# A Mamba-2 layer with a mixture of experts: stores moved ahead in a queue, a sum of squares further back, gathers one more adding ahead

## The chip, the cores and the metric

The kernel runs on one core of a Trainium2 chip. Its engines work side by side, each from its own instruction queue: TensorE (PE in the profile; its weight loads PEld), VectorE (DVE), ScalarE (ACT), GpSimd (POOL), and SyncE (SP), which here only issues DMAs. They meet at semaphores: an instruction waits until a count is reached, and everything behind it on its engine waits with it. The metric is the device time of one execution in microseconds (us), the median of several. The kernel before takes 827.92 us, the median of 3 runs between 827.14 and 828.87.

## The reference

The input is 2048 tokens of 512 numbers. They are normalised, and the result feeds two branches, whose outputs are added to the input:

```python
xn = _layernorm(x, axis=-1)
x = x + mamba2(xn, ...) + moe(xn, ...)
```

The first branch is a Mamba-2 layer. A projection gives gate `z`, values `x`, state vectors `B` and `C`, and a time step for each of 16 heads; `x`, `B` and `C` pass a convolution over four tokens and a silu. A scan with decay follows, worked in chunks, and then a gate, a norm over the row's mean square, and a projection back:

```python
y = (Y_diag + Y_off) + x * D_skip
y = y * silu(z)
y = y * rsqrt(mean(y * y) + EPS) * norm_w
return y @ out_proj_w.T
```

The second branch scores 8 experts for each token, takes the best two, and adds their two-layer networks (512 to 192 to 512), weighted by a softmax over the two scores.

## The kernel before, in words

The tokens are worked in 16 tiles of 128, called t; two tiles make a group g, and c = t % 2 says which half of the group a tile is. In the body of tile t the engines work on the scan of tile t, on the in-projection of group g+1 (nine stages: four in an even tile, five in an odd one, on the tiles `pi`, `xs` and `zs`), in even tiles on the normalising and turning of group g+2 (`xin`, `xh` and its remainder `xl`), and on the end of tile t-1. Nothing plans the order: each engine's function writes its own instructions for all tiles, and semaphores do the rest.

The end of a tile goes over all engines. GpSimd adds and gates `y` (L516, L519). ScalarE squares it (L665), and GpSimd's `sums` folds eight blocks into one (L463 to L467). TensorE's `project` makes the output product into `po` (L1360), and then one more product adds the squares over the partitions (L1363, into a column of the bank `pk`). VectorE's `variance` reads that (L934), GpSimd's `factor` raises it to the power -1/2 (L472), and VectorE's `finish` multiplies, adds the residual `res` and writes `o` (L944). SP's `store` then sends `o` to memory, and `load_res` fetches the next residual into the same buffer.

SP issues its DMAs in the order in which they are written, and each waits in that queue for what it needs. In an even tile these are: the input of group g+2, the decay rows of tile t+1 spread over the partitions (`m`, L350), those of tile t (`e`, L355), the store of `o` (L365, waits for `finish`), the residual (L361), the normalised rows of group g+2 (L341), and the decay rows of group g+1 (L345). The rows stored by L341 are gathered by the experts later; but VectorE also waits for this store in `group_low` (L837), where it takes the remainder `xl` of the turned rows, and TensorE waits for `xl` before it makes the state product (L1465).

VectorE's order in the middle of a tile is: `variance`, `decayed(0)` (L1129), `finish`, in even tiles `group_low`, `decayed(1)`, `own(0)` (L1139, the tile's `y`), a stage, `own(1)`, then the adding of the state into `carry` (L1219). TensorE has: `project` and its sum of squares, in even tiles the turning of group g+2, the product `off(0)` (L1400), a stage, `off(1)`, `diag(0)` (L1407), the state product, `diag(1)`, the other stages, and the transposes of the next tile, which wait for the carry adding. GpSimd has `xdd` (L488), `sums`, `factor`, the decay of `carry` (L511), and the adding and gating of `y`.

In tiles 13 and 14 GpSimd also puts 32 columns of a routing table into memory (`put`, L479), and loads the table back (L506). VectorE makes the choice of experts for each expert tile (L1047 and on), and the expert weights are split into a high and a low part (`ew`).

After the scan come 39 expert tiles j (`J`). TensorE's body for j is: turn the gathered rows of j+2 (L1481), the down product of j-1 (L1511), the turning of the hidden values of j, the gate and up product of j+1 (L1498). ScalarE writes the result `yo` (L768). GpSimd gathers rows by the table into two buffers `xg` (L526), and adds results to the output in memory with an indirect DMA (L538). A gather waits until TensorE has turned what its buffer held; an adding waits for its result and for addings before it, for which SP watches. The loop before:

```python
for j in range(J + 1):
    if j + 3 < J:
        gather(j + 3)
    if j:
        add_rows(j - 1)
```

Of the kernel before, what the change touches and what calls it, by code (L numbers as in the profile page):

```python
# [30 lines left out]
G = T // 2  # L31
# [76 lines left out]
def block(nc, x, w_in, w_dtr, w_out, conv_w_in, conv_b_in, dt_bias, a_log, d_skip_in, norm_w_in, w_gu, w_down, ident_in,  # L108
          tri_in, row_in, tok_in, sel_in, tab_in, lag_in, out):
    with ExitStack() as ctx:  # L110
# [220 lines left out]
        def sync(sp):  # L331
# [31 lines left out]
            def store(t):  # L363
                sp.wait_ge(o_done, t + 1)
                sp.dma_start(out_t[t], o[:, :]).then_inc(o_out, 16)  # L365
# [29 lines left out]
            for t in range(T):  # L395
                g, c = t // 2, t % 2
                if c == 0 and g + 2 < G:
                    load_x(g + 2)
                if t + 1 < T:
                    load_decays(t + 1)  # L400
                if t:
                    load_decays2(t)
                    store(t - 1)
                    load_res(t)
                if c == 0 and g + 2 < G:
                    store_xn(g + 2)
                if c == 0 and g + 1 < G:
                    store_rows(g + 1)
                if t == T - 3:
                    sp.wait_ge(in_full, NP * (G - 1))  # L410
                    sp.dma_start(lag[:, :], lag_in).then_inc(lag_in_s, 16)
# [26 lines left out]
        def gpsimd(pool):  # L438
# [43 lines left out]
            for t in range(T):  # L482
# [13 lines left out]
                    put(0, 6)  # L496
                elif t == T - 2:
                    put(22, 26)
                if t:
                    factor(t - 1)  # L500
                if t == T - 3:
                    put(6, 10)
# [6 lines left out]
                pool.wait_ge(yoff, 2 * t + 2)  # L509
                need(pool, cadd, 2 * t)  # L510
                pool.tensor_tensor(carry[:, :, :, :], carry[:, :, :, :], heads(cd, c), ALU.mult).then_inc(cdec, 1)  # L511
                if t == T - 3:
                    put(10, 14)
                pool.wait_ge(yd, 2 * t + 2)
# [33 lines left out]
            sums(T - 1)  # L548
            factor(T - 1)
            gather(2)  # L550
            for j in range(J + 1):
                if j + 3 < J:
                    gather(j + 3)
                if j:
                    add_rows(j - 1)
            for i in range(2):
                pool.wait_ge(y_out[i], 16 * ((J + 1 - i) // 2))

# [233 lines left out]
        def vector(dve):  # L792
# [324 lines left out]
            for t in range(T):  # L1117
# [70 lines left out]
                    decayed(0)  # L1188
                if c == 0 and g + 1 < G:
                    decay_rows(g + 1)  # L1190
                if t:
                    variance(t - 1)
                if more:
                    decayed(0)
                if t:
                    finish(t - 1)
                if c == 1 and prepares:
                    time_steps(g + 2, 0, 2)
                if c == 0 and prepares:
                    group_low(g + 2)  # L1200
                decayed(1)
                own(0)
                for n in taken[2:3]:
                    stage(g + 1, n)
                if c == 1 and prepares:
                    time_steps(g + 2, 2, 5)
                own(1)
# [58 lines left out]
        def tensor(pe):  # L1266
# [84 lines left out]
            def project(t):  # L1351
                if t < T - 1:
                    pe.wait_ge(ygate, t + 1)
                need(pe, o_done, t)
                if t == 0:
                    pe.wait_ge(wo_done, XB)
                for b in range(XB):
                    if t == T - 1 and b % 4 == 0:
                        pe.wait_ge(last_gate, b // 4 + 1)
                    mm = pe.matmul(po[:, :], y[:, b, :], wo[:, b, :], start=b == 0, stop=b == XB - 1)  # L1360
                mm.then_inc(op, 1)
                pe.wait_ge(tree, 3 * t + 3)
                pe.matmul(pk_ss, ysq[:, 0, :], ones[:, :], start=True, stop=True).then_inc(ss, 1)  # L1363

# [20 lines left out]
            for t in range(T):  # L1385
# [62 lines left out]
                    off(0)  # L1448
                stages(2)
                off(1)  # L1450
                pe.wait_ge(m_done, t + 1)
                diag(0)
                if t == T - 1:
# [70 lines left out]
            def expert_of(j):  # L1524
                return pe.value_load(eidx[0:1, bass.ds(j, 1)], min_val=0, max_val=E - 1)
# [24 lines left out]
            turn(0, 0, 0)  # L1550
            turn(1, 1, 0)
            project(T - 1)
            gate_up(0, 0, expert_of(0))
            for j in range(9):
                body(j, j % 2, j // 2)
# [65 lines left out]
```

## Time and profile before

| | |
|---|---|
| median of 3 runs | 827.92 us |
| the profiled execution | 825.24 us |
| its span | 823.4 us |
| TensorE busy | 663.7 us (81%) |
| VectorE busy | 536.2 us (65%) |
| ScalarE busy | 372.9 us (45%) |
| GpSimd busy | 359.4 us (44%) |
| granted TensorE clock, mean | 0.931 of full |
| largest parts of the last chain | PE 33%, DVE 26%, issue 12%, DMA 12% |

The span runs from the first to the last recorded instruction; the execution's own time has 1.8 us around it. Busy shares are means over stretches that differ: the preparation (to about 80 us), the scan (to about 600 us), and the experts. So they are read by stretch, and within a stretch by what ended an engine's idle time, which the timeline gives in brackets behind an instruction. "Issue" and "remote" are times for which the trace names no releaser. Line numbers are those of the kernel before; in the changed kernel they are up to ten higher.

### The profile page before, as it was taken

What the parts mean: (1) busy time and instruction counts of PE and PEld (TensorE: products, weight loads), DVE (VectorE), ACT (ScalarE), POOL (GpSimd) and SP (SyncE); (2) the same over time, 40 slices, a digit from 0 to 9 for tenths busy, and PEclk for the clock granted to TensorE, in tenths of its full rate; (3) what the DMA queues carried; (4) which work ended last, traced back from release to release, by engine and by line L of the source; (5) the groups of instructions that cost most, each with busy time, mean ns of one, the idle gap of its engine ahead of it and who ended that gap; (6) DMA issues with size and microseconds to landing.
All of it is one profiled execution on the core that took longest, in us unless ns stands there. A gap on an engine that the chain in (4) does not pass through costs nothing.

```text
span 823.4 us, 12621 instructions
## 1 busy us (share of the span) xinstructions
PE 663.7 (81%) x4157; PEld 535.9 (65%) x4158; DVE 536.2 (65%) x1097; ACT 372.9 (45%) x786; POOL 359.4 (44%) x258
## 2 busy tenths in 40 slices
PE   4773999899799799889979988651667898888992
PEld 4673877668578478567767775530436787777771
DVE  5973979679778778787977986606665533333330
ACT  3638664464454653735545545061215443333331
POOL 1322425334345243434343343886354554555542
PEclk9997999999999899999999999776888999999996
DMA  8432302313213122220331130562154556666553
GB/s 267 182 119 101 105 26 103 117 39 103 81 58 120 53 77 92 87 79 26 103 129 58 47 104 1 185 206 54 52 173 88 105 103 112 104 113 112 104 95 46
DMA packets 32996, 80.91 MB, mean 98 GB/s; under 512 B 5842, under 2 KB 10962, under 8 KB 30770
## 3 DMA queue, kind: packets, MB, share of 16 engines
q1 hardware_dynamic: 21522, 52.75, 19.1%
q0 software_dynamic: 10144, 21.62, 14.6%
q10 hardware_dynamic: 1280, 5.90, 2.2%
q8 instruction: 29, 0.48, 0.2%
q14 instruction: 21, 0.17, 0.1%
HBM read 60.42 MB, written 19.86 MB: 98 GB/s over the span
## 4 chain that ended last, share of the span: by engine, by line
PE 33%; DVE 26%; issue 12%; DMA 12%; POOL 8%; ACT 5%; SPq 1%; another core or an unknown queue 1%; DVEq 0%; ACTq 0%; POOLq 0%
PE pi L1335 8%; DMA xg<-xn_d,tab 8%; PE po L1360 6%; PE pd L1511 4%; PE pg L1498 3%; PE py L1400 3%; DVE xs L912 3%; POOL tab_d L479 3%; DVE xs L900 3%; PE pxb L1465 2%; PE py L1407 2%; DMA xn_d<-xin 2%; DVE y L1139 2%; DVE zs L906 2%; PE px L1481 2%
## 5 line engine op out<-in xcount | busy, mean ns | idle before, releaser
L1335 PE MATMUL pi<-xh,whl 128*128 128x256 f32 x1152 | 170.0, 291 | 5.4 <-DVE zs L906 3.8
L1335 PEld LDWEIGHTS pi<-xh,whl 128*128 128x128 f32 x1152 | 151.3, 195 | 9.8 <-issue 9.8
L900 DVE SCALAR_TENSOR_TENSOR xs<-raw,conv_w,xs 128x256 f32<-128x256 f32 x240 | 116.5, 552 | 12.9 <-ACT xs L625 12.9
L1360 PE MATMUL po<-wo,y 128*128 128x512 f32 x256 | 115.0, 602 | 4.1 <-issue 4.1
L538 POOL DMA_INDIRECT out<-yo,tab x39 | 61.8, 1585 | 80.3 <-ACT yo L768 69.0
L1335 PE MATMUL pi<-xl,whl 128*128 128x256 f32 x576 | 93.3, 285 | 0.0
L1360 PEld LDWEIGHTS po<-wo,y 128*128 128x128 f32 x256 | 48.3, 194 | 59.0 <-issue 58.8
L1335 PEld LDWEIGHTS pi<-xl,whl 128*128 128x128 f32 x576 | 80.3, 192 | 0.0
L647 ACT ACTIVATE m<-m,cs_tok 128x128 f32<-128x128 f32 x256 | 79.4, 388 | 0.5
L628 ACT ACTIVATE zs<-pi 128x512 f32<-128x512 f32 x32 | 19.1, 598 | 113.8 <-PE pi L1335 113.8
L516 POOL TENSOR_TENSOR y<-y,e 128x1024 f32<-128x1024 f32 x15 | 35.8, 2383 | 73.1 <-DVE y L1139 73.1
L1498 PE MATMUL pg<-ew,xgh 128*128 x312 | 67.1, 359 | 0.5 <-DVE xgl L1239 0.5
L1498 PEld LDWEIGHTS pg<-ew,xgh 128*128 128x128 f32 x312 | 55.0, 195 | 0.8 <-issue 0.8
L463 POOL TENSOR_TENSOR ysq<-ysq 128x512 f32<-128x512 f32 x16 | 28.0, 1747 | 61.2 <-ACT ysq L665 55.1
L488 POOL TENSOR_TENSOR xdd<-xdt,dec 128x1024 f32<-128x1024 f32 x15 | 29.1, 1938 | 57.2 <-DVE xdt L1157 57.2
L1465 PE MATMUL pxb<-xdd,btok 128*128 128x512 f32 x60 | 38.1, 769 | 19.5 <-DVE xl L837 19.5
L1170 DVE TENSOR_TENSOR m<-m,cbm 128x2048 f32<-128x2048 f32 x16 | 50.8, 3174 | 0.9
L526 POOL DMA_INDIRECT xg<-xn_d,tab x39 | 42.2, 1082 | 19.8 <-PE px L1481 11.4
L511 POOL TENSOR_TENSOR carry<-carry,cd 128x1024 f32<-128x1024 f32 x15 | 29.0, 1935 | 45.9 <-PE py L1400 45.9
L1511 PE MATMUL pd<-ew,hh 96*128 x156 | 45.9, 415 | 1.4 <-DVE hl L1253 1.4
L1407 PEld LDWEIGHTS py<-m,xdt 128*64 128x64 f32 x512 | 30.2, 147 | 24.1 <-DVE y L1139 14.0
L1139 DVE SCALAR_TENSOR_TENSOR y<-xs,d_skip,py 128x128 f32<-128x128 f32 x128 | 35.8, 342 | 14.8 <-remote 8.8
(192 smaller groups left out, 1231.1 us busy)
## 6 DMA issues: line engine op xcount, KB each, us to landing
m<-cs_d SPq DMA_DIRECT2D x16, 1024.0 KB, 4.7
e<-cs_d SPq DMA_DIRECT2D x32, 256.0 KB
w_as_read<-in_w_in SPq DMA_DIRECT2D x9, 512.0 KB, 8.2
res<-in_x SPq DMA_DIRECT2D x16, 256.0 KB
out<-o SPq DMA_DIRECT2D x16, 256.0 KB
ew<-in_w_gu ACTq DMA_DIRECT2D x5, 768.0 KB, 4.8
xin<-in_x SPq DMA_DIRECT2D x6, 512.0 KB, 3.5
xn_d<-xin SPq DMA_DIRECT2D x6, 512.0 KB, 3.8
```

What stands on the lines that cost most here:

```text
L526: pool.indirect_dma_start(xg[j % 2][:, :], None, xn_d, bass.IndirectOffsetOnAxis(ap=tab[:, j, 0:1].bitcast(U32), axis=0)).then_inc(xg_in[j ...
L538: pool.indirect_dma_start(out, bass.IndirectOffsetOnAxis(ap=tab[:, j, 0:1].bitcast(U32), axis=0), yo[j % 2][:, :], None, compute_op=ALU.ad ...
L647: act.activation(m[c][:, hd, :], m[c][:, hd, :], ACT.Relu, bias=cs_tok[:, t % RING, hd:hd + 1], scale=-1.0).then_inc(seg, 1)
L900: dve.scalar_tensor_tensor(out=xs[par][:, b, :], in0=raw[:, b, k:k + GT], scalar=conv_w[:, b, k:k + 1], in1=xs[par][:, b, :], op0=ALU.mult ...
L1139: ins = dve.scalar_tensor_tensor(out=y[:, b, :], in0=xs[par][:, b, tok], scalar=d_skip[:, b:b + 1], in1=py[1][:, b - 4 * half, :], op0=ALU ...
L1170: dve.tensor_tensor(m[c][:, :, :], m[c][:, :, :], cbm[:, :].unsqueeze(1).broadcast_to([P, HEADS, P]), ALU.mult).then_inc(m_done, 1)
L1335: mm = pe.matmul(bank[:, hf, :], whl[:, n, lo, k, hf * P:(hf + 1) * P], xx[:, k, :], start=k3 == 0, stop=k3 == 11)
L1360: mm = pe.matmul(po[:, :], y[:, b, :], wo[:, b, :], start=b == 0, stop=b == XB - 1)
L1407: mm = pe.matmul(py[1][a * HD:(a + 1) * HD, b, :], xdt[:, 4 * half + b, a, :], m[c][:, a * XB + 4 * half + b, :], start=True, stop=True)
L1465: mm = pe.matmul(pxb[half][:, :, :].rearrange("p b l -> p (b l)"), btok[:, :], xdd[:, 4 * half:4 * half + 4, :, :].rearrange("p b a d -> p ...
L1498: mm = pe.matmul(pg[par][:, 0:2 * F], xx[par][:, k, :], of(ww, e, k), start=n == 0, stop=n == 11)
L1511: mm = pe.matmul(pd[par][:, :], xx[par][:, k, :], of(ww, e, k), start=n == 0, stop=n == 5)
```

## The change

Three things move; no instruction is added or taken away.

The first is on SP. In even tiles the stores of the normalised rows and of the decay rows now come before the store of `o` and the load of `res`. SP's queue in tile 10, where `xin_113` is the input buffer of group 7; before:

```order
L334 DMA xin_113<-in_x 128x2x512
L350 DMA m_100<-cs_d 128x2048
L355 DMA e_107<-cs_d 64x1024 x2
L365 DMA out<-o 128x512
L361 DMA res<-in_x 128x512
L341 DMA xn_d<-xin_113 128x2x512
L345 DMA cs_d<-rt 32x128
```

and now:

```order
L334 DMA xin_113<-in_x 128x2x512
L350 DMA m_100<-cs_d 128x2048
L355 DMA e_107<-cs_d 64x1024 x2
L341 DMA xn_d<-xin_113 128x2x512
L345 DMA cs_d<-rt 32x128
L365 DMA out<-o 128x512
L361 DMA res<-in_x 128x512
```

`xn_d` and `cs_d` have moved up by two places, ahead of the store that waits for `o`.

The second is the end of a tile. TensorE's product over the squares moves from `project` to behind `off(1)`; VectorE's `variance` moves behind `decayed(1)` and `finish` behind the stage that follows `own(0)`; GpSimd's `factor` moves behind the decay of `carry`, except in the last tile. In tile 14 this passes more than the one instruction. GpSimd's queue there, from the end of `sums` to the adding of `y`, where `rstdy` is the factor and `tab_d` the table; before:

```order
L467 TENSOR_TENSOR ysq<-ysq 128x128
L479 DMA tab_d<-pairs,slot_row 4992x2 x4
L472 TENSOR_TENSOR rstdy<-var,nhalf 128x1
L479 DMA tab_d<-pairs,slot_row 4992x2 x6
L506 DMA tab<-tab_d 128x78
L511 TENSOR_TENSOR carry<-carry,cd_79 128x1024
L516 TENSOR_TENSOR y<-y,e_107 128x1024
```

and now:

```order
L468 TENSOR_TENSOR ysq<-ysq 128x128
L480 DMA tab_d<-pairs,slot_row 4992x2 x10
L507 DMA tab<-tab_d 128x78
L512 TENSOR_TENSOR carry<-carry,cd_79 128x1024
L473 TENSOR_TENSOR rstdy<-var,nhalf 128x1
L519 TENSOR_TENSOR y<-y,e_107 128x1024
```

The factor has moved behind six more stores of the table, the load of the table and the decay of `carry`.

The third is in the expert loop: a gather comes ahead of one more adding. GpSimd's queue where the loop begins, with `xg_154` and `xg_155` the two gather buffers, and `yo_162` and `yo_163` the two result buffers; before:

```order
L472 TENSOR_TENSOR rstdy<-var,nhalf 128x1
L526 DMA xg_154<-xn_d,tab 128x512
L526 DMA xg_155<-xn_d,tab 128x512
L526 DMA xg_154<-xn_d,tab 128x512
L538 DMA out<-yo_162,tab 2304x512
L526 DMA xg_155<-xn_d,tab 128x512
L538 DMA out<-yo_163,tab 2304x512
```

and now:

```order
L473 TENSOR_TENSOR rstdy<-var,nhalf 128x1
L529 DMA xg_154<-xn_d,tab 128x512
L529 DMA xg_155<-xn_d,tab 128x512
L529 DMA xg_154<-xn_d,tab 128x512
L529 DMA xg_155<-xn_d,tab 128x512
L541 DMA out<-yo_162,tab 2304x512
L529 DMA xg_154<-xn_d,tab 128x512
L541 DMA out<-yo_163,tab 2304x512
```

The first adding now has four gathers behind the last factor ahead of it, not three, and so on through the loop.

The diff:

```diff
--- before.py
+++ after.py
@@ -400,12 +400,13 @@
                     load_decays(t + 1)
                 if t:
                     load_decays2(t)
-                    store(t - 1)
-                    load_res(t)
                 if c == 0 and g + 2 < G:
                     store_xn(g + 2)
                 if c == 0 and g + 1 < G:
                     store_rows(g + 1)
+                if t:
+                    store(t - 1)
+                    load_res(t)
                 if t == T - 3:
                     sp.wait_ge(in_full, NP * (G - 1))
                     sp.dma_start(lag[:, :], lag_in).then_inc(lag_in_s, 16)
@@ -496,7 +497,7 @@
                     put(0, 6)
                 elif t == T - 2:
                     put(22, 26)
-                if t:
+                if t == T - 1:
                     factor(t - 1)
                 if t == T - 3:
                     put(6, 10)
@@ -509,6 +510,8 @@
                 pool.wait_ge(yoff, 2 * t + 2)
                 need(pool, cadd, 2 * t)
                 pool.tensor_tensor(carry[:, :, :, :], carry[:, :, :, :], heads(cd, c), ALU.mult).then_inc(cdec, 1)
+                if t:
+                    factor(t - 1)
                 if t == T - 3:
                     put(10, 14)
                 pool.wait_ge(yd, 2 * t + 2)
@@ -548,11 +551,11 @@
             sums(T - 1)
             factor(T - 1)
             gather(2)
-            for j in range(J + 1):
+            for j in range(J + 2):
                 if j + 3 < J:
                     gather(j + 3)
-                if j:
-                    add_rows(j - 1)
+                if j >= 2:
+                    add_rows(j - 2)
             for i in range(2):
                 pool.wait_ge(y_out[i], 16 * ((J + 1 - i) // 2))
 
@@ -1188,20 +1191,20 @@
                     decayed(0)
                 if c == 0 and g + 1 < G:
                     decay_rows(g + 1)
-                if t:
-                    variance(t - 1)
                 if more:
                     decayed(0)
-                if t:
-                    finish(t - 1)
                 if c == 1 and prepares:
                     time_steps(g + 2, 0, 2)
                 if c == 0 and prepares:
                     group_low(g + 2)
                 decayed(1)
+                if t:
+                    variance(t - 1)
                 own(0)
                 for n in taken[2:3]:
                     stage(g + 1, n)
+                if t:
+                    finish(t - 1)
                 if c == 1 and prepares:
                     time_steps(g + 2, 2, 5)
                 own(1)
@@ -1359,6 +1362,8 @@
                         pe.wait_ge(last_gate, b // 4 + 1)
                     mm = pe.matmul(po[:, :], y[:, b, :], wo[:, b, :], start=b == 0, stop=b == XB - 1)
                 mm.then_inc(op, 1)
+
+            def squares(t):
                 pe.wait_ge(tree, 3 * t + 3)
                 pe.matmul(pk_ss, ysq[:, 0, :], ones[:, :], start=True, stop=True).then_inc(ss, 1)
 
@@ -1448,6 +1453,10 @@
                     off(0)
                 stages(2)
                 off(1)
+                if t:
+                    if c == 0 and g + 1 < G:
+                        pe.wait_ge(rows_copied, g + 2)
+                    squares(t - 1)
                 pe.wait_ge(m_done, t + 1)
                 diag(0)
                 if t == T - 1:
@@ -1550,6 +1559,7 @@
             turn(0, 0, 0)
             turn(1, 1, 0)
             project(T - 1)
+            squares(T - 1)
             gate_up(0, 0, expert_of(0))
             for j in range(9):
                 body(j, j % 2, j // 2)
```

## Rows read from the trace of the kernel before

**Rows 1.** Windows: stretch, length, busy us (instructions) of each engine, clock, DMA share, GB/s.

```profile
300.00:400.00 100.00, 92.69 (x632) 72.84 (x631) 81.06 (x171) 48.41 (x111) 39.86 (x27) 0.98 0.24 80
720.00:760.00 40.00, 35.16 (x197) 30.70 (x196) 15.14 (x34) 14.99 (x33) 21.65 (x17) 1.00 0.64 110
```

**Rows 2.** Waits, 150 to 540 us: engine, line, waited for: total, times, longest us.

```profile
DVE xl L837 <- DMA xn_d<-xin: 25.2, 5, 5.9
...
PE pxb L1465 <- DVE xl L837: 19.5, 5, 4.8
```

**Rows 3.** Timeline, tiles 8, 10: start, us, engine, line, op, out<-in, count, idle, releaser.

```profile
352.14 1.19 PE L1465 MATMUL pxb<-xdd,btok 128*128 128x512 f32 x1 [4.77 <-DVE xl L837]
...
401.30 1.00 DVE L827 TENSOR_SCALAR xin<-xin,ln 128x512 f32<-128x512 f32 x2 [0.51 <-POOL ln L446]
...
406.53 0.38 PE L1363 MATMUL pk<-ones,ysq 128*128 128x1 f32 x2 [1.33 <-POOL ysq L467]
...
409.07 1.04 ACT L595 CAST xh<-pxb 128x512 fp32r<-128x512 f32 x2
...
409.46 0.14 DVE L934 TENSOR_SCALAR var<-pk 128x1 f32<-128x1 f32 x1
...
410.26 0.75 DVE L944 SCALAR_TENSOR_TENSOR o<-po,rstdy,res 128x512 f32<-128x512 f32 x1
...
411.91 0.45 SPq L341 DMA_DIRECT2D xn_d<-xin  x1
...
415.72 1.29 DVE L837 TENSOR_TENSOR xl<-pxb,xh 128x512 fp32r<-128x512 f32 x2 [4.71 <-DMA xn_d<-xin]
...
417.16 3.38 PE L1465 MATMUL pxb<-xdd,btok 128*128 128x512 f32 x4 [3.58 <-DVE xl L837]
...
422.65 1.28 DVE L1219 TENSOR_TENSOR carry<-pxb,carry 128x512 f32<-128x512 f32 x2
```

**Rows 4.** Timeline, expert tiles.

```profile
651.20 0.60 PE L1481 MATMUL px<-ident,xg 128*128 128x128 f32 x4
...
714.69 0.65 PE L1481 MATMUL px<-ident,xg 128*128 128x128 f32 x4 [1.07 <-DMA xg<-xn_d,tab]
...
718.11 1.59 POOL L538 DMA_INDIRECT out<-yo,tab  x1 [2.80 <-ACT yo L768]
...
718.91 0.60 PE L1481 MATMUL px<-ident,xg 128*128 128x128 f32 x4
...
720.01 0.99 POOL L526 DMA_INDIRECT xg<-xn_d,tab  x1 [0.30 <-issue]
...
724.50 0.65 PE L1481 MATMUL px<-ident,xg 128*128 128x128 f32 x4 [1.28 <-DMA xg<-xn_d,tab]
...
796.37 0.66 PE L1481 MATMUL px<-ident,xg 128*128 128x128 f32 x4 [0.86 <-DMA xg<-xn_d,tab]
```

**Rows 5.** Timeline, odd tile 11.

```profile
446.07 1.93 POOL L511 TENSOR_TENSOR carry<-carry,cd 128x1024 f32<-128x1024 f32 x1 [3.99 <-PE py L1400]
...
446.95 1.98 PE L1465 MATMUL pxb<-xdd,btok 128*128 128x512 f32 x4
...
448.70 0.69 DVE L912 SCALAR_TENSOR_TENSOR xs<-tx,xs 128x512 f32<-128x512 f32 x1
```

**Rows 6.** Timeline, tiles 14 and 15.

```profile
549.24 0.59 PE L1363 MATMUL pk<-ones,ysq 128*128 128x1 f32 x2 [7.66 <-POOL ysq L467]
...
554.20 0.58 POOL L472 TENSOR_TENSOR rstdy<-var,nhalf 128x1 f32<-128x1 f32 x1
...
563.77 0.59 POOL L506 DMA_DIRECT2D tab<-tab_d  x1 [1.46 <-DMA tab_d<-pairs,slot_row]
...
563.90 1.12 DVE L1139 SCALAR_TENSOR_TENSOR y<-xs,d_skip,py 128x128 f32<-128x128 f32 x4 [6.09 <-remote]
...
564.38 1.94 POOL L511 TENSOR_TENSOR carry<-carry,cd 128x1024 f32<-128x1024 f32 x1
...
564.94 4.01 DVE L1047 TENSOR_TENSOR ecmp<-row,end 1x312 f32<-1x312 f32 x1
...
566.26 2.35 POOL L516 TENSOR_TENSOR y<-y,e 128x1024 f32<-128x1024 f32 x1
...
590.66 1.14 PE L1400 MATMUL py<-xs,carry 128*128 128x128 f32 x8
```

## The prediction

> **What bounds the kernel now.** I read the windows first, then the waits, then the timeline of one even tile, one odd tile, the two last tiles and a few expert tiles. In the scan (tiles 0 to 15, up to about 600 us) TensorE works 92.7 of every 100 us [rows 1]; in the expert stretch it works 35.16 of 40 us, so 12% is idle there although it is the only engine near its limit. The reader is to look for what ends those gaps.
>
> The waits name one in the scan [rows 2]: five times TensorE's state product (L1465) waits for VectorE's `xl`, 19.5 us in total, and `xl` in turn waits for the store of the normalised rows, 25.2 us. In the same even tiles the closing sum of squares (L1363) waits for GpSimd, 1.33 us in tile 10 [rows 3]. The timeline of even tile 10 shows why [rows 3]: the rows were normalised at 402.30, but SP issues their store at 411.91, 0.9 us after VectorE's `o` of the tile before, because the store of `o` stands ahead of it. `xl` could have run when its other half was cast, at 410.11; it runs at 415.72, and TensorE's L1465 at 417.16 after 3.58 us idle.
>
> In the expert stretch GpSimd issues, in turn, an adding and a gather. The turn at 714.69 frees a buffer 0.65 us later; the gather for it begins at 720.01, behind the adding of 718.11 that has waited 2.80 us for its result; and TensorE's turn at 724.50 waits 1.28 us for that gather [rows 4]. So the loop is: result, adding, gather, landing, turn.
>
> **The change part by part: even tiles 2, 4, 6, 8, 10.** The store of normalised rows moves ahead of the store of `o` on SP. It can go at 402.30 and lands well before 410, so VectorE's `xl` starts when the cast ends, 410.11 instead of 415.72: 5.6 us earlier [rows 3]. That is more than VectorE's idle 4.71, since `o` (0.75) and the variance no longer stand ahead. They come back later: variance 0.14 and `o` 0.75 now stand before the carry adding (L1219), and `y` must wait some 0.3 (estimate) for the products. So L1219 starts 5.6 - 0.9 - 0.3 = 4.4 us earlier. TensorE loses the waits of 1.33 and 3.58, and the state product, 3.38 after the idle, should take the 1.98 of the odd tile [rows 3, 5]: 6.3 us. Its next transposes need L1219, so the smaller number decides: 4.4 x 5 = 22 us. Bounds: 2.5 (what is late next is VectorE's conv and POOL's carry, hardly moved) and 5.0 (all that VectorE gains without the `y` wait, and a little): 12 to 25.
>
> SP also issues the decay rows earlier, which costs nothing; the store of `o` and the load of `res` issue some 7 us later (estimate), covered by the next use of either, a tile later, half of the 65.0 us from tile 8 to tile 10 [rows 3].
>
> **Odd tiles 1 to 11.** Nothing waits for normalised rows there, and the sum of squares is not waited for. What remains is the cost: `o`, which lay in a gap of VectorE, now stands behind the `xs` of 448.70, which ends at 449.39, and so before the second `y`, L1219 and the gate of the next group. Its factor on GpSimd now follows the carry: 446.07 + 1.93 + 0.58 = 448.6, so it is there in time, with 0.8 us to spare [rows 5, 6]. I take 0.75 x 6 = +4.5 us; bounds 0 (TensorE has its own work) and 1.5 x 6 = 9 (the carry late by as much). Tile 12 is even but has no rows to store: `o` there costs +1.0 likewise (0 to 2). The scan: -22 + 4.5 + 1.0 = -16.5 us.
>
> **Tiles 13 and 14: GpSimd's queue.** Here 32 small table stores stand in GpSimd's queue, and it works without a gap until the table is loaded at 563.77 [rows 6]. Before, the factor of tile 13 ran between them at 554.20, and `o` right after it. Now the factor stands behind the last stores, the table load and the carry: 564.38 + 1.94 = 566.3, factor to 566.9. VectorE's `o` waits for it, and behind `o` on VectorE stand the second `y`, the expert choice, the first weight parts and the carry adding. So `y` ends at 566.9 + 0.75 + 1.12 = 568.8, 3.8 us later than 565.0. GpSimd's `y` adding (566.26 before) waits for that: 2.5 us later. TensorE's 7.66 us wait for the squares, in front of two products and their multiplies [rows 6], goes, since the sum moves behind the second product, but what it frees ends in the same VectorE queue, so it gains nothing. I take +2.6, that of GpSimd's `y` adding, to which VectorE's `ecmp` seems tied: 4.01 us, ending 0.34 after that adding. Bounds 0 (VectorE is also late before, by a wait of 6.09 that the trace calls remote; it could fall into the new one, or come after it) and +6.
>
> The row says that a VectorE instruction of 312 numbers took 4.01 us while GpSimd worked on `carry` and `y` [rows 6]. The Trainium skill, "SBUF — State Buffer", section "SBUF: two separate sides", calls the port pair shared by VectorE and GpSimd an exclusive lock, held for a whole instruction by whichever starts first. By that rule `ecmp` again ends with GpSimd's adding, and the term is +2.6; without it 3.7 of the 4.01 would be saved and the term would be 3.8 - 3.7 = about 0. The trace agrees with the rule here.
>
> Tile 15: the variance now follows the second product (1.14) and the rest of a VectorE multiply [rows 6], so the factor, and behind it on GpSimd the first gather, issue some 1.6 us later (estimate). TensorE's first turn waits for it, the last projection stands behind the turn, and the closing sum behind that. +1.6, bounds 0 and 2.5. Together +4.2.
>
> **Expert stretch.** The gather for tile j+3 now stands ahead of the adding for j-2. It issues when the turn of j+1 ends, 0.65 us into the body, not after an adding that begins 3.4 us into it and takes 1.59. That is 4.6 us earlier (715.4 in place of 720.01), against a wait of 1.28, so the wait goes everywhere. What is left is a body without a wait: 714.69 to 718.91, 4.22 us. The 30 bodies between the turns at 651.20 and 796.37 take 145.17 us, 4.84 each; at 4.22 they take 126.6: -18.5 us [rows 4]. The idle share agrees: 12% of 4.84 is 0.59 [rows 1]. GpSimd needs 0.99 + 1.59 + two gaps of 0.3 = 3.2 us of the 4.22. The adding isn't held up, as TensorE's turn lies ahead of the down product in every body. What is late next is TensorE itself. Bounds: -9 (period 4.55, if results or landings stand in the way every second body) and -19.5. Bodies before 651 and after 796 gain nothing: there weight parts, and then the last results, set the pace.
>
> **The sum.** -16.5 + 4.2 - 18.5 = -30.8 against the profiled execution (825.24, span 823.4, some 1.8 around it), whose span is where all rows come from. It is 2.7 under the median of 827.92; I take the difference off the median: 797.1, so 797.
>
> **The rivals.** (a) The expert bodies gain half, because gathers and addings now share the queue more evenly and a landing comes late: -9.3 in place of -18.5, 806. For it: the DMA engines are busy 64% there already. Against: 7.7 us from issue to need (two bodies of 4.22 less the turn), where 4.5 were enough (720.01 to 724.50). (b) The scan gives its gain back: the factor behind the carry comes late in most tiles, and `o` holds VectorE 1.3 us in each of 13 tiles: +17, 814. For it: only 0.8 us to spare in odd tiles. Against: those 0.8 us are there, and in even tiles `xl` and more stand ahead of `o` as well. (c) More gain: `xs` after L1219 slips in between two GpSimd instructions, as short VectorE work can, and the lateness in tiles 13 to 15 is hidden: 5 x 1 + 4.2 more, 788. (d) Slower: the addings fall behind. Each stands behind a gather that waits for a turn. If a result is ready before the turn is through, every adding goes 0.99 + 0.3 us late; through the two result buffers ScalarE stops, and the body grows to 4.84 + 1.29: +38.7 in place of -18.5, 854. It decides once the turn ends later than 1.3 us before the result is written; now it ends 2.8 us before (3.42 - 0.65). (e) Nothing changes, because the gaps only move to other waits: 828.
>
> **How the numbers follow.** Forecast 60% (own range 790 to 805), (a) 13%, (b) 10%, (c) 10%, (d) 3%, (e) 4%. The range 787 to 812 holds the forecast, (a) and most of (c), 8 in 10. A measurement of this kernel can tell about 0.2%, 1.7 us, from no change. Faster: the forecast, (a), (b), (c): 93%. Of (e) three quarters count as the same, 3%; slower is (d) and the rest, 4%.
>
> **What would show it.** In the changed profile: SP's store of normalised rows within 1 us of their normalising; no wait of L1465 for `xl`; two successive tiles in some 61.5 us, where the state product (L1465) of tile 10 follows that of tile 8 after 65.0 (417.16 - 352.14); VectorE's `o` in tile 14 waiting some 10 us for its factor; expert bodies of 4.2 us with no wait for gathers. It is wrong if the carry adding isn't 4 us earlier in even tiles, if tile 14's `o` doesn't wait, or if the expert bodies stay above 4.5.

## The result

The changed kernel takes 781.47 us, the median of eight runs between 779.31 and 784.72; the kernel before took 827.11 beside it (eight runs, 825.43 to 828.87). The ratio is 0.9448, with a 95% interval of 0.9429 to 0.9467. The time lies 5.5 us below the range of the prediction. The profiled execution has a span of 779.7 us against 823.4, so 43.7 us have to be found.

The windows come first, as in [rows 1]: a stretch of the scan, and one of expert tiles.

```profile
273.00:372.00 99.00, 95.08 (x679) 77.14 (x676) 83.20 (x176) 50.80 (x114) 43.54 (x27) 1.00 0.27 94
696.00:736.00 40.00, 40.00 (x234) 36.74 (x232) 16.16 (x37) 17.81 (x39) 24.61 (x19) 1.00 0.70 128
```

TensorE is busy 96% of the scan window, where it was 92.7%, and all of the expert window, where it was 35.16 of 40 us. The waits of 150 to 540 us, the view of [rows 2], no longer hold a line in which the state product (now L1474) or `xl` (L840) waits. These stand there in their place:

```profile
ACT e L726 <- DMA e<-cs_d: 33.2, 11, 23.1
...
PE pxb L1427 <- DVE carry L1222: 11.7, 6, 6.7
...
PE pi L1338 <- DVE zs L909: 3.8, 5, 0.9
```

TensorE now waits for VectorE's carry adding (about 1.0 us in each even tile, 6.7 in tile 13) and `zs`. The first line is new and will matter: ScalarE waits 23.1 us, once, for a load of `e`.

To cut the span into pieces I took the transposes at a tile's start (L1422 before, L1427 after), in every tile; those of tiles 10, 11, 12 and 15 are shown. Timeline of the kernel before:

```profile
390.85 1.04 PE L1422 MATMUL pxb<-ident,xs 128*128 128x128 f32 x8
...
424.56 1.04 PE L1422 MATMUL pxb<-ident,xs 128*128 128x128 f32 x8
...
455.79 1.04 PE L1422 MATMUL pxb<-ident,xs 128*128 128x128 f32 x8
...
579.54 1.97 PE L1422 MATMUL pxb<-ident,xs 128*128 128x128 f32 x8 [19.78 <-DVE carry L1219]
```

and of the changed kernel:

```profile
367.21 1.03 PE L1427 MATMUL pxb<-ident,xs 128*128 128x128 f32 x8
...
396.79 1.09 PE L1427 MATMUL pxb<-ident,xs 128*128 128x128 f32 x8 [1.00 <-DVE carry L1222]
...
426.90 1.03 PE L1427 MATMUL pxb<-ident,xs 128*128 128x128 f32 x8
...
555.32 1.97 PE L1427 MATMUL pxb<-ident,xs 128*128 128x128 f32 x8 [24.79 <-DVE carry L1222]
```

| stretch | before | after | moved by | predicted |
|---|---|---|---|---|
| start to tile 2 | 127.19 | 128.94 | +1.75 | +0.75 |
| even tiles 2 to 10 (five) | 172.53 | 147.39 | -25.1 | -22 |
| odd tiles 3 to 11 (five) | 156.07 | 150.57 | -5.5 | +3.75 |
| tile 12 to the first table store | 52.18 | 51.61 | -0.6 | +1.0 |
| first table store to the table's load | 55.80 | 58.83 | +3.0 | 0 |
| table's load to the transposes of tile 15 | 15.77 | 17.98 | +2.2 | +2.6 |
| from there to the first gate and up product | 30.22 | 30.37 | +0.15 | +1.6 |
| expert tiles, to the end | 213.64 | 194.01 | -19.6 | -18.5 |

Even tiles took 33.7 to 35.5 us before and 29.4 to 29.6 after; odd tiles 31.2 and 30.1. The expert bodies between the turns of 8 and 38 take 4.19 us each: 125.64 in place of 145.17, by the turns at 626.74 and 752.38 (after) and [rows 4].

Even tile 10 in the timeline of the changed kernel, for [rows 3]:

```profile
379.53 0.38 SPq L341 DMA_DIRECT2D xn_d<-xin  x1
...
387.26 1.27 DVE L840 TENSOR_TENSOR xl<-pxb,xh 128x512 fp32r<-128x512 f32 x2
...
388.38 0.28 PE L1368 MATMUL pk<-ones,ysq 128*128 128x1 f32 x2
...
389.62 1.98 PE L1474 MATMUL pxb<-xdd,btok 128*128 128x512 f32 x4
...
395.45 1.28 DVE L1222 TENSOR_TENSOR carry<-pxb,carry 128x512 f32<-128x512 f32 x2
```

The store leaves as soon as the rows are normalised (378.50 to 379.50); `xl`, the sum of squares and the state product follow without idle time, and the state product takes 1.98 us.

### The profile page after: what moved, and what is told of

Its sections match the earlier page's. It is cut to its first block, busy times and chain, and to the rows that moved or that the text cites. A ratio compares the mean times of both kernels' runs of the same rounds, so it can differ in the third digit from the quotient of the medians.

```text
span 779.7 us, 12627 instructions
## 1 busy us (share of the span) xinstructions
PE 650.7 (83%) x4157; PEld 533.6 (68%) x4158; DVE 523.2 (67%) x1097; ACT 372.8 (48%) x786; POOL 359.8 (46%) x258
## 4 chain that ended last, share of the span: by engine, by line
PE 43%; DVE 34%; POOL 7%; issue 6%; DMA 4%; ACT 3%; SPq 0%; DVEq 0%; ACTq 0%; POOLq 0%
PE pg L1507 10%; PE pi L1338 9%; DVE xs L903 8%; PE pd L1520 7%; PE po L1363 6%; DVE y L1142 4%; POOL tab_d L480 3%; PE py L1405 3%; DVE step_acc L871 2%; PE px L1490 2%; POOL ln L447 2%; PE py L1412 2%; DVE carry L1222 2%; DVE xs L915 2%; DMA e<-cs_d 2%
## 5 line engine op out<-in xcount | busy, mean ns | idle before, releaser
L529 POOL DMA_INDIRECT xg<-xn_d,tab x39 | 40.5, 1039 | 26.5 <-PE px L1490 21.3
L1427 PE MATMUL pxb<-ident,xs 128*128 128x128 f32 x128 | 18.8, 295 | 36.8 <-DVE carry L1222 36.8
L1173 DVE TENSOR_TENSOR m<-m,cbm 128x2048 f32<-128x2048 f32 x16 | 47.8, 2986 | 0.9
L1132 DVE TENSOR_TENSOR e<-py,e 128x512 f32<-128x512 f32 x32 | 22.0, 686 | 37.0 <-PE py L1405 31.3
L1256 DVE TENSOR_TENSOR hl<-phs,hh 96x256 fp32r<-96x256 f32 x39 | 16.4, 421 | 43.4 <-ACT hh L783 43.4
```

The costliest lines, as they stand in the source:

```text
L529: pool.indirect_dma_start(xg[j % 2][:, :], None, xn_d, bass.IndirectOffsetOnAxis(ap=tab[:, j, 0:1].bitcast(U32), axis=0)).then_inc(xg_in[j ...
L1173: dve.tensor_tensor(m[c][:, :, :], m[c][:, :, :], cbm[:, :].unsqueeze(1).broadcast_to([P, HEADS, P]), ALU.mult).then_inc(m_done, 1)
```

## The experiments

Each kernel ran beside runs of the kernel before on the same chip; ratios are to those, with 95% intervals.

### The parts alone

**Only SyncE's order.** In the kernel before, `store(t - 1)` and `load_res(t)` are moved behind `store_xn` and `store_rows`, nothing else.

```diff
-                    store(t - 1)
-                    load_res(t)
                 if c == 0 and g + 2 < G:
                     store_xn(g + 2)
                 if c == 0 and g + 1 < G:
                     store_rows(g + 1)
+                if t:
+                    store(t - 1)
+                    load_res(t)
```

> The kernel before, with only SyncE's reorder: the stores of normalised rows and of decay rows ahead of the store of `o` and the load of `res`. Variance, finish, factor, squares and gathers stay. Theory S (the early store makes the scan's gain): the wait of TensorE's state product for VectorE's `xl` (19.5 us before) goes, the wait of 1.33 us for the squares stays, and odd tiles and tiles 13 to 15 stay as they are; even tiles lose about 4 us each, 20 to 24 us in all, so 803 to 808 us. Rival M (the later places of variance, finish and factor make the gain, the store alone only moves the wait): less than 8 us, above 819. Between them both parts are needed.

796.22 us, ratio 0.9629 (0.9591 to 0.9668): 29.4 us faster, more than either theory said. Tiles 2 to 11 take 297.20 us in its profile, no more than the 297.96 of the changed kernel: the early store alone makes the whole gain of the scan, in the odd tiles too. The waits of this kernel from 120 to 450 us show that the wait for the squares stays and no longer matters, as the carry adding is as late:

```profile
PE pk L1364 <- POOL ysq L468: 7.3, 6, 1.3
...
PE pxb L1423 <- DVE carry L1220: 1.7, 5, 0.3
```

**Only the gather loop**, shifted in the kernel before (`range(J + 2)`, `add_rows(j - 2)`), and **all but the gather loop**, put back in the changed kernel.

> The kernel before, with only the gather loop shifted by one adding. If the expert stretch's gain (19.5 us between the turns of 8 and 38) is the gather's alone: bodies of 4.19 us as in the changed kernel, scan as before, 807 to 809 us. If part of it came from elsewhere (the last projection without its closing sum, a first gather that lands otherwise), bodies stay above 4.4 and the time above 814 us.

> The changed kernel, with the gather loop as before. If the parts add up: bodies of 4.84 us again, 781.5 + 19.5 = 801 us. If the earlier scan also changes what the expert stretch does, the time is off 801 by more than 3 us.

807.48 us, ratio 0.9759 (0.9717 to 0.9802), and 802.44 us, 0.9705 (0.9657 to 0.9752). In the first the turns of 8 and 38 stand 125.5 us apart, bodies of 4.18 us; in the second TensorE waits for gathers 15 times again between 635 and 765 us. The expert half is the gather's, and it adds to the scan's.

**Both, and nothing else.** The two edits above in the kernel before.

> The kernel before, with SyncE's reorder and the shifted gather loop, and nothing else: variance, finish, factor and squares stay where they were. Theory N (the other moves earn nothing in the scan and cost in tiles 12 to 15, where the changed kernel needs 128.4 us from the transposes of tile 12 to those of tile 15, and the kernel with SyncE's reorder alone 123.7): the two single gains add up, 796 - 19.5 = 777 us, some 4 to 5 us below the changed kernel. Rival: the other moves carry a part of the gain that shows only with the faster expert stretch: 781 us or more.

775.75 us, ratio 0.9374 (0.9324 to 0.9425), below the interval of the changed kernel. So the later variance, `finish`, `factor` and squares, as they stand in the change, cost some 6 us (0.9448 against 0.9374). By the traces these lie in tiles 12 to 14, which take 122.5 us here and 128.4 in the changed kernel.

### Why odd tiles gained

Timeline at the start of odd tile 11, of the kernel before:

```profile
425.28 0.69 DVE L906 SCALAR_TENSOR_TENSOR zs<-zs,pi 128x512 f32<-128x512 f32 x1 [1.35 <-ACT zs L628]
...
425.29 2.39 POOL L519 TENSOR_TENSOR y<-y,zs 128x1024 f32<-128x1024 f32 x1
...
425.89 2.34 DVE L912 SCALAR_TENSOR_TENSOR xs<-tx,xs 128x512 f32<-128x512 f32 x1
...
429.58 0.64 PE L1298 MATMUL pxb<-xh,wrs 128*48 128x256 f32 x4 [0.91 <-DVE xdt L1157]
```

and of the changed kernel:

```profile
396.65 0.68 DVE L909 SCALAR_TENSOR_TENSOR zs<-zs,pi 128x512 f32<-128x512 f32 x1
397.24 1.29 DVE L915 SCALAR_TENSOR_TENSOR xs<-tx,xs 128x512 f32<-128x512 f32 x1
...
398.06 2.73 POOL L522 TENSOR_TENSOR y<-y,zs 128x1024 f32<-128x1024 f32 x1
...
400.71 0.71 PE L1301 MATMUL pxb<-xh,wrs 128*48 128x256 f32 x4
```

Before, VectorE waited 1.35 us for ScalarE's `zs`; meanwhile GpSimd's gate began, and the short `xs` behind `zs` took 2.34 us, to 0.55 after the gate's end. `xdt` came late, and TensorE's router waited 0.91 us for the banks of `pxb` that `xdt` reads. After, `zs` is ready, `xs` begins ahead of the gate, and the router doesn't wait. To see whether this order is the cause, one wait was added to the kernel before:

```diff
                 pool.wait_ge(inz_free, NZ * (g + 1))
+                if c == 0 and g + 1 < G:
+                    pool.wait_ge(xs_done, (g + 1) * NX + 3)
                 pool.tensor_tensor(y[:, :, :], y[:, :, :], zs[g % 2][:, :, c * P:(c + 1) * P], ALU.mult).then_inc(ygate, 1)
```

> The kernel before; GpSimd's gate of even tiles (the tile whose end opens an odd tile) also waits until VectorE's second `xs` of the next group is done, so that `xs` runs ahead of the gate and not under it. It tests why odd tiles became 1.1 us shorter although nothing was taken from them. Theory G (in the kernel before `xs` starts behind the gate and takes 2.34 us until the gate ends, `xdt` is late, and TensorE's router waits 0.9 us): the router's wait goes and odd tiles take 30.2 in place of 31.2 us, 4 to 7 us in all, 819 to 822 us. Rival: the odd tile's gain comes from somewhere else (the projection ahead of it is no longer late), or the later gate costs as much as `xs` gains: within 2 us of the kernel before.

821.88 us, ratio 0.9932 (0.9909 to 0.9954): 6.0 us faster, with odd tiles of 30.15 us. In the timeline `zs` is as late as before, but `xs` goes first:

```profile
423.61 0.69 DVE L908 SCALAR_TENSOR_TENSOR zs<-zs,pi 128x512 f32<-128x512 f32 x1 [1.34 <-ACT zs L630]
424.22 0.69 DVE L914 SCALAR_TENSOR_TENSOR xs<-tx,xs 128x512 f32<-128x512 f32 x1
...
425.07 2.39 POOL L521 TENSOR_TENSOR y<-y,zs 128x1024 f32<-128x1024 f32 x1 [1.53 <-DVE xs L914]
```

So the order of `xs` and the gate is the cause. The later `o` costs the odd tiles nothing: they take 30.1 to 30.2 us (30.3 once) with `o` in its old place (SyncE's order, alone or with the gather loop), ahead of the carry adding (the changed kernel) and behind it (the best kernel below).

### Tiles 13 to 15

The timeline of the changed kernel, tiles 13 and 14, from SyncE's load of tile 15's `m`, which comes 2.95 us after ScalarE's first expert weight load:

```profile
496.28 0.34 SPq L350 DMA_DIRECT2D m<-cs_d  x1
...
501.54 1.09 SPq L355 DMA_DIRECT2D e<-cs_d  x2
...
517.06 1.06 ACT L726 ACTIVATE e<-e 128x1024 f32<-128x1024 f32 x1 [23.07 <-DMA e<-cs_d]
...
520.68 1.26 POOL L464 TENSOR_TENSOR ysq<-ysq 128x512 f32<-128x512 f32 x1 [2.87 <-ACT ysq L668]
...
537.34 0.59 POOL L507 DMA_DIRECT2D tab<-tab_d  x1 [1.46 <-DMA tab_d<-pairs,slot_row]
...
540.43 0.75 DVE L947 SCALAR_TENSOR_TENSOR o<-po,rstdy,res 128x512 f32<-128x512 f32 x1 [13.44 <-POOL rstdy L473]
...
542.13 0.46 DVE L1050 TENSOR_TENSOR ecmp<-row,end 1x312 f32<-1x312 f32 x1
...
542.29 2.51 POOL L519 TENSOR_TENSOR y<-y,e 128x1024 f32<-128x1024 f32 x1 [1.90 <-DVE y L1142]
...
544.96 2.31 DVE L1058 SCALAR_TENSOR_TENSOR pf<-ef 1x18 f32<-1x18 f32 x1
```

ScalarE's work on `e` starts 15.5 us after the load was issued at 501.54 (before the change 10.6: 530.41 to 541.04); its last packet lands 13.9 us after the second of the two issues. So ScalarE squares late, and GpSimd stands idle 2.87 us between its table stores. Then `o` of tile 14 waits 13.44 us for the factor, which stands behind the table's load. The first experiment gives GpSimd its old order in these tiles:

```diff
-                if t == T - 1:
+                if t >= T - 3:
                     factor(t - 1)
...
-                if t:
+                if 0 < t < T - 3:
                     factor(t - 1)
```

> The changed kernel, but in tiles 13, 14 and 15 GpSimd makes its factor where the kernel before had it (between the small table stores in tiles 13 and 14, ahead of the carry in tile 15). Theory F: in tile 14 `o` waits 13.4 us for the factor behind the table stores, and everything behind it on VectorE is late; and the store of `o` of tile 12, which waits for such a factor as well, holds back the loads of the last decays on SyncE's queue, so they land late (14.0 us from issue). Then the wait goes, `o` of tile 14 runs some 11 us earlier, the landing shortens to about 10.6, and the time falls by 5 to 13 us to 768 to 776. Rival W (the expert weight loads, issued earlier against the tables, are what slows the landing, and the table stores bound tile 14 whatever `o` does): the landing stays at 14 us, the time falls by less than 3 us, above 778.

770.29 us, ratio 0.9325 (0.9288 to 0.9362), some 10 below the changed kernel by the ratios. Theory F's other half came in part: ScalarE's work on `e` starts 12.0 us after the issue (501.02 to 512.97), where the changed kernel had 15.5. Its timeline in tile 14:

```profile
525.54 0.75 DVE L947 SCALAR_TENSOR_TENSOR o<-po,rstdy,res 128x512 f32<-128x512 f32 x1 [1.94 <-POOL rstdy L473]
...
534.51 0.59 POOL L507 DMA_DIRECT2D tab<-tab_d  x1 [1.46 <-DMA tab_d<-pairs,slot_row]
...
539.99 1.29 DVE L1222 TENSOR_TENSOR carry<-pxb,carry 128x512 f32<-128x512 f32 x2 [1.83 <-POOL carry L512]
```

`o` runs at 525.54 and the carry adding 5.5 us after the table's load; in the changed kernel it took 16.7 (554.00 - 537.34). The kernel before could not have this either: there VectorE's variance waits 14.83 us, until 549.86, with both halves of the decayed `e` behind it. The trace names no releaser for that wait; it ends as the product over the squares ends (549.24 + 0.59, [rows 6]), which the variance reads. So, by the traces, the later variance and squares do help in tile 14, and the later factor took more than they gave.

The load of `m` was tried by itself, in the changed kernel:

```diff
-                if t + 1 < T:
+                if t + 1 < T - 1:
                     load_decays(t + 1)
                 if t:
                     load_decays2(t)
+                if t == T - 3:
+                    load_decays(T - 1)
```

> The changed kernel; on SyncE's queue only the load of tile 15's first decays (`m`) moves, ahead of the store of `o` of tile 12, for which the queue waits until 494.9 us. Theory M (this load is held back behind that store, 2.9 us into ScalarE's eight expert weight loads, and so the loads of `e` behind it land 14.0 us after issue in place of 10.6): `m` is issued near 488, `e` lands within 12 us, GpSimd's wait of 2.9 us for the squares goes and the table is loaded 2 to 3 us earlier: 778 to 779.5 us. Rival X (the expert weight loads, which now start 15 us after the first table store and not 20, slow the landing by themselves): no change, 781 to 782 us.

781.58 us, ratio 0.9435 (0.941 to 0.946), the same as the changed kernel. Yet the timeline has all the rest of theory M:

```profile
490.40 0.33 SPq L350 DMA_DIRECT2D m<-cs_d  x1
...
506.12 1.09 SPq L355 DMA_DIRECT2D e<-cs_d  x2
...
516.85 1.06 ACT L728 ACTIVATE e<-e 128x1024 f32<-128x1024 f32 x1 [18.26 <-DMA e<-cs_d]
...
539.05 0.58 POOL L509 DMA_DIRECT2D tab<-tab_d  x1 [1.46 <-DMA tab_d<-pairs,slot_row]
```

ScalarE's work on `e` starts 10.7 us after the issue, GpSimd no longer waits, and from the first table store (483.08) to the load are 56.0 us, as before the change. But that first store comes 2.8 us later after the transposes of tile 12 than in the changed kernel, whose tile 12 took 31.7 us, while this one's took 33.2. With the same code up to there two other kernels took 32.8 and 32.9, so the profile of the changed kernel may hold a short tile 12. The mechanism is shown; that it is worth time is not.

The last kernel of this group keeps all instructions of the scan as in the 775.75 us kernel, and moves variance, `finish` and squares in tiles 13 to 15 alone.

```diff
-                if t:
+                if 0 < t < T - 3:
                     variance(t - 1)
...
                 decayed(1)
+                if t >= T - 3:
+                    variance(t - 1)
```

(`finish` and squares likewise.)

> The kernel with SyncE's reorder and the shifted gather loop (775.8 us), and beside them, in tiles 13 to 15 alone, VectorE's variance behind the second decayed `e`, `o` behind the first own `y`, and TensorE's closing sum behind the second product; the factor on GpSimd stays between the table stores. Theory L (in tile 14 VectorE's variance waits 14.8 us for that sum with both decayed `e` behind it; moved, they no longer wait, as in the kernel with the factor back, where the table load is followed by tile 15's transposes after 6.8 us and not 15.8): 8 to 10 us below 775.8, 766 to 768 us, 2 to 4 below the kernel with the factor back, which also makes tile 12 longer. Rival (the gain of that kernel needs the moves in the tiles before as well): within 3 us of 775.8.

776.04 us, ratio 0.936 (0.9328 to 0.9392): no gain. By the trace, tiles 12 to 14 take 117.5 us in place of 122.5, so 5 of the 8 to 10 us came. Two things stood against it. One table store on GpSimd in tile 14 took 6.07 us, where most take 0.96:

```profile
537.26 6.07 POOL L480 DMA_INDIRECT tab_d<-pairs,slot_row  x1 [0.30 <-issue]
```

From the first table store to the table's load are 61.5 us here, and 55.8 in the kernel without these moves; the next section has the same store and what held it. And tiles 2 to 11 took 304.1, with the very instructions that took 299.4 in the kernel without these moves and 297.2 in the one with SyncE's order alone; the last section has what the traces show of that. The rival's number came out, for other reasons than the rival's.

### `o` further back still

TensorE's new waits, 1.0 us for the carry and 0.7 to 0.9 for `zs`, suggested `o` ahead of the carry adding as their cause. In the kernel with the factor back, `finish` of tiles 0 to 11 was put behind the carry adding:

```diff
-                if t:
+                if t >= T - 3:
                     finish(t - 1)
                 if c == 1 and prepares:
                     time_steps(g + 2, 2, 5)
...
+                if 0 < t < T - 3:
+                    finish(t - 1)
```

> The kernel with the factor back between the table stores; VectorE's `o` of tiles 0 to 11 moved from the place ahead of the second `y` to the end of the tile's work. Theory V (`o`, 0.75 us ahead of the carry adding, makes TensorE wait 1.0 us for the carry in even tiles and 0.9 us for `zs` in tiles where the wait was 0.24 before): both waits shrink, 0.7 us a tile in 11 tiles, 762 to 765 us. Rival T (the scan's tiles are TensorE's own work by now; with SyncE's reorder alone, where `o` lies elsewhere, two tiles take 59.4 us, against 59.6 with it): less than 3 us, above 767.

838.12 us, ratio 1.0134 (1.0104 to 1.0164): 68 us more than the kernel that it came from, and far outside both theories. The timeline names the queue:

```profile
310.25 0.74 DVE L947 SCALAR_TENSOR_TENSOR o<-po,rstdy,res 128x512 f32<-128x512 f32 x1
...
311.02 0.35 SPq L365 DMA_DIRECT2D out<-o  x1
...
311.95 0.39 SPq L350 DMA_DIRECT2D m<-cs_d  x1
312.38 1.09 SPq L355 DMA_DIRECT2D e<-cs_d  x2
...
319.13 1.06 ACT L726 ACTIVATE e<-e 128x1024 f32<-128x1024 f32 x1 [4.86 <-DMA e<-cs_d]
```

SyncE's store waits for `o`, and behind it stand `m` and `e` for the next tiles; ScalarE waits 61.1 us for `e`, in eight waits between 150 and 450 us. The proof is the same kernel with these stores a tile later in SyncE's queue:

```diff
-                if t:
+                if 2 <= t <= T - 3:
+                    store(t - 2)
+                    load_res(t - 1)
+                if t >= T - 3:
                     store(t - 1)
                     load_res(t)
```

> The kernel with `o` at the end of a tile's VectorE work, which took 838 us; only on SyncE's queue the store of that `o` and the load of `res` now stand behind the next tile's loads of `m` and `e`. Theory Q (the slowness was SyncE's queue: `m` and `e` waited behind a store that waited for the late `o`, ScalarE's `e` waited 61 us in nine tiles for them): the tiles are 29 to 30 us again, 763 to 771 us. Of these, 762 to 766 if `o` ahead of the carry adding had cost 0.7 us a tile, 767 to 771 if it had cost nothing. Rival: `o` at the end itself delays something on VectorE or TensorE (the projection's buffer is free later): above 790 us.

767.37 us, ratio 0.9261 (0.9222 to 0.9301), the best kernel here, 7.4% below the kernel before. Even tiles take 28.85 us (29.4 to 29.6 with `o` ahead of the carry adding), odd ones 30.11 as ever. That is 3 us in the scan; whether the time differs from the 770.29 us kernel's the intervals don't tell.

In this kernel's tile 14 too one table store on GpSimd took six times as long as the others:

```profile
528.67 1.74 DVE L572 TENSOR_TENSOR ew<-ew 128x1536 fp32r<-128x1536 f32 x1
...
529.12 6.07 POOL L483 DMA_INDIRECT tab_d<-pairs,slot_row  x1 [0.30 <-issue]
...
533.14 1.21 DVE L575 TENSOR_TENSOR ew<-ew 96x1024 fp32r<-96x1024 f32 x1
```

From 528.67 to 534.35 VectorE makes low parts of expert weights, four instructions without a gap. They were moved behind the carry adding:

```diff
-                    for e in ((0, 1), (2, 3, 4))[c]:
-                        expert_low(dve, e)
+                    if t == T - 1:
+                        for e in (2, 3, 4):
+                            expert_low(dve, e)
...
+                if t == T - 2:
+                    for e in (0, 1):
+                        expert_low(dve, e)
```

> The kernel of 767.4 us (`o` at the end of a tile, its store behind the next loads); in tile 14 VectorE makes the low parts of the first two experts' weights behind the carry adding and not ahead of it. Theory P (a small table store on GpSimd took 6.07 us in place of 0.96 while VectorE made those four parts, 5.8 us of work, so the table, GpSimd's carry decay and the carry adding behind it came 5.1 us late): every store takes about 1 us, the table is loaded 56.4 us after the first store in place of 61.5, and the transposes of tile 15 come 5 us earlier. If `xdt` of tile 15 then waits for the parts on VectorE, 1 to 3 us of that remain, 764 to 766 us; if not, 762 to 763 us. Rival (the store is slow for a reason of its own, its queue or its DMA): the long store stays, 767 to 768 us.

772.86 us, ratio 0.9341 (0.9312 to 0.937): slower. No store took over 1.5 us, and the transposes of tile 15 came 43.4 us after those of tile 14, 5.1 sooner. But the parts then held `xdt` of tile 15:

```profile
542.18 3.36 DVE L575 TENSOR_TENSOR ew<-ew 96x1024 fp32r<-96x1024 f32 x1
...
548.27 1.27 DVE L1163 TENSOR_TENSOR xdt<-pxb,dt_tok 128x512 f32<-128x512 f32 x2
```

One of them took 3.36 us where it takes 1.2 alone, and the first gate and up product came 39.4 us after the transposes, not 30.4. Theory P was right on the store; the gain was given back with more on top.

## The prediction, step by step

**Even tiles, -22, measured -25.1.** The early store, `xl` without a wait, the state product of 1.98 and the missing wait for squares came as said. The rule that the carry adding decides held for tile 10, from which it was worked: 33.71 us became 29.58, 4.1 less, where 4.4 were predicted. What failed was to let tile 10 stand for five. It was the shortest of them, with the smallest wait for `xl` (3.58; the mean is 19.5 / 5 = 3.9 by [rows 2], and tile 8 has 4.77 by [rows 3]); the others took up to 35.5, and all take 29.4 to 29.6 now.

**Odd tiles, +3.75, measured -5.5.** This is the step that failed most ("I take 0.75 x 6 = +4.5 us"), 9 of the 13 us between -30.8 and -43.7, and it had the wrong sign. I charged VectorE's `o` to odd tiles because it moved in front of their last instructions, though nothing on TensorE waited there, and saw no gain because nothing waits for normalised rows in them. The wait that they did have, TensorE's 0.91 us for `xdt`, stood in the trace; it came from the even tile's lateness, through the order of `xs` and the gate. Rival (c) named that mechanism for `xs`, and 5 us as its size, but only as a case of 1 in 10.

**Tile 12, +1.0, measured -0.6**, and tile 1 (+0.75, within the +1.75 of the start). Tile 1 itself took 30.13 us for 30.20, so the charge wasn't paid there either. Tile 12 differs by more than that from kernel to kernel, so it says nothing.

**First table store to table's load, 0, measured +3.0.** A step that was left out. The prediction followed the factor to `o` and `o` to VectorE's queue, but not `o` to its store, and that store to the loads behind it on SyncE. "Covered by the next use" was thought of the store and of `res` alone. With `m` ahead of that store the 3 us go from this stretch.

**Tile 14, +2.6, measured +2.2.** `o` waited 13.4 us where some 10 were expected, since the table's load was late too. The size came out by another instruction than the one named, which was luck: `ecmp` began 0.16 us ahead of GpSimd's adding and took 0.46 us, not the 4.01 of [rows 6], and a `pf` of 18 numbers, which began at 544.96, 0.08 after GpSimd's gate, took 2.31. The Trainium skill ("SBUF — State Buffer", section "SBUF: two separate sides") gives the port pair to whichever of the two starts first, and the trace agrees with it, on both instructions. What the prediction called no gain, the later squares, was none only because of the factor: with the factor back the carry adding came 11 us sooner after the table's load.

**Tile 15, +1.6, measured +0.15.** The first gather was issued 1.3 us later after the transposes, as reckoned, but TensorE began to turn its rows 3.6 us after that (569.03 to 572.64), where it had been 5.1 (591.92 to 597.02). The landing was taken as fixed; why it came sooner isn't shown.

**Expert tiles, -18.5, measured -19.6.** The mechanism was right and the size near: 4.19 us a body for 4.22, and no wait for gathers. The thirty bodies gave 19.5 us, the end of the stated bounds.

## What to carry to other kernels

A queue that issues in order passes on the latest of its waits: before an instruction is moved on one engine, follow what it releases to its DMA, and that DMA to everything behind it in its queue, as `m` and `e` stood behind the store of `o`. Measure each tile of a loop, not one, and look for small waits in the tiles that the change doesn't touch, since an engine that is no longer late changes who comes first there. And time the parts of a change apart: here one moved store and one shifted loop made more than the whole.

## What the hardware showed that was not expected

Where VectorE and GpSimd meet, the same instructions at nearly the same times can come out in another order. In tile 2 of the 775.75 us kernel GpSimd's first fold of the squares began 12.65 us after the tile's transposes, amid a run of VectorE's `xs`, and took 1.50 us:

```profile
141.84 1.50 POOL L464 TENSOR_TENSOR ysq<-ysq 128x512 f32<-128x512 f32 x1 [2.24 <-ACT ysq L666]
```

In the kernel with the late moves alone, whose instructions are the same there, it began 0.17 us later after the transposes, and two `xs` more went ahead of it:

```profile
141.22 2.30 POOL L464 TENSOR_TENSOR ysq<-ysq 128x512 f32<-128x512 f32 x1 [2.23 <-ACT ysq L666]
```

TensorE's wait for the squares went from 1.3 to 2.1 us with it. Four of the five even tiles of that kernel from 2 to 10 had folds of 2.2 to 2.3 us and took 30.1 to 31.8 us; the fifth, with a fold of 1.51, took 29.3. The 0.17 us alone are not the cause: with SyncE's order alone the fold of tile 2 began as late after the transposes (12.82), with `xs` in the same places, and took 1.52 us. What sets the order isn't shown, nor why some of the longer tiles lost more than that wait. With the squares behind the second product (the changed kernel and those made from it, but for the one of 838 us) even tiles 2 to 10 stayed within 0.2 us of each other in the profiles here; in the best kernel they did so with folds of 2.31 us.

A run of VectorE instructions can keep GpSimd out as a whole: the store of 6.07 us waited through four of them, not one, and took 0.96 when they were gone. In the kernel with the factor back the same four met GpSimd's decay of `carry`, which began at 535.11 in the middle of the second and took 4.84 us, where it takes 1.94 elsewhere; it ended 1.8 us after the last of them. It isn't so for every run, as the fold of 1.50 us shows.
